# Second attention of a gated decoder: the last weight splits wait for the router's z, VectorE divides the last tile, three up products of the second experts stand in the last pair

## The chip, the cores and the metric

One Trainium2 chip, eight cores. Each core takes 16 of the 128 sequences and runs the whole network on them by itself; nothing is exchanged. A core has TensorE (PE, matrix products into PSUM), VectorE (DVE), ScalarE (ACT), GpSimd (POOL) and SyncE (SP), each with its own in-order queue of instructions, and DMA queues. The metric is the device time of one execution in microseconds (us), that of the slowest core.

## What is computed

x is (128, 64, 128): 128 sequences of 64 tokens with 128 features, so 1024 tokens a core. Four residual blocks follow each other; tanh(g) are scalar gates.

```python
x = x + tanh(g_xattn[0]) * attention_0(layernorm(x), ctx, ctx)          # 16 heads of 8
x = x + tanh(g_ffn[0]) * experts_0(layernorm(x))                        # 32 experts, 8 per token, and a shared one
x = x + tanh(g_xattn[1]) * attention_1(layernorm(x), ctx, mask)         # 16 heads of 64
x = x + tanh(g_ffn[1]) * experts_1(layernorm(x))                        # 8 experts, 2 per token, 512 wide

# attention_1, per head:  softmax(q @ k.T * 64**-0.5) @ v, then @ Wout.T + b_out
# experts_1:
logits = z @ router_w.T;  weights, chosen = softmax(top_k(logits, 2))
out = sum over the two chosen e of weights[e] * (gelu(z @ w1[e].T + b1[e]) @ w2[e].T + b2[e])
```

## The kernel before

It is written engine by engine: each stage is a block in which every engine has a function of its own, and the order of the instructions in these functions is the order in which they run. Engines meet by semaphores: `.then_inc(s, 1)` after an instruction, `wait_ge(s, n)` ahead of another. Between two blocks stands a barrier of all engines. Products in full precision are made as three: a 32-bit operand is split into a rounded high part and a low remainder (names `_hi`, `_lo`), and hi*hi, hi*lo and lo*hi are added up in PSUM.

**The second attention** (`attention_1`, L1053 to L1457) goes over four pairs (i = 0 to 3). A pair is 256 tokens, four sequences, in two tiles t of 128 tokens. For a pair TensorE makes the scores of tile 0 and tile 1 (`score`: two mask products of 512 columns and 64 small ones, L1349, L1359), VectorE takes the maximum and subtracts it (`softmax_shift`, L1164, L1166), ScalarE takes the exponential (L1276), VectorE sums and inverts (`denominators`, L1171, L1173), GpSimd divides in place (`normalize`, L1114, two halves of 512 columns for each tile, semaphore `normed`), TensorE transposes the probabilities (`turn_probs`, L1369), ScalarE copies them out of PSUM (`keep_turned`, L1254), TensorE weighs the values (`weigh_values`, L1381, 64 small products a tile), ScalarE and VectorE split the result (`output_high`, L1262, `o_hi`; `output_low`, L1178, `o_lo`), and TensorE projects it (`output`, L1390 to L1392, 24 products), one pair later. Values, keys and q of the next pair go through three PSUM banks, `work`, in a fixed round; chunks 2 and 3 of the last pair's values are made in the last pair itself and copied by ScalarE.

**What else runs there.** GpSimd loads and splits the weights of the second experts in eight chunks of 1024 columns (`load`, L1119, a DMA; `split`, L1131 the rounded part, L1133 the remainder). Chunks 6 and 7 are split between its divisions of pair 2 and of pair 3; split 6 waits for `chained`, which VectorE raises when the LayerNorm scale of the first 512 tokens is done (L1211). In pair 2 VectorE then normalizes these 512 tokens for the second router (`f1.normalize`, four instructions of L114, tile `z`, semaphore `f1.z_ready`). In the last pair TensorE stands after the first score tile for this z, transposes it (`turn_z`, L145, into the third `work` bank), makes the second score tile, the projection of pair 2 and the router's logits (L162), and goes on to the transposes of the probabilities. VectorE, after the two reciprocals of the last pair, copies the logits (L277), ranks the experts (L182, L183, L189, L192, ... to L289), updates x for pair 2 (L1155) and makes the four `o_lo`.

**The second experts** (`experts_1`, L1460 to L1641) go over two groups n of 512 tokens, and in each over 32 steps q (8 experts of four pieces of 128). Step g = 32n + q makes an up product (three of 512 columns, L1539 to L1541) into one of four PSUM banks `up`, and the down product of step g - 6 (L1522 to L1524). ScalarE takes the Gelu (L1576, `active`) and the high part (L1567); VectorE the low part (L1607) and every fourth high part (L1605). At the start TensorE also transposes the router's weights (L306) and the last attended pair (L1529); VectorE adds that pair to x, takes the LayerNorm of the second 512 tokens among its low parts, and TensorE makes their logits (L162) at step 16.

## Time and profile before

| | us |
|---|---|
| median of 3 runs (373.81 to 374.52) | 373.96 |
| the profiled execution | 374.76 |
| its slowest core (core 1), first to last instruction | 373.0 |
| the other seven cores | 369.3 to 370.9 |
| PE busy on core 1 | 319.7 (86%) |
| DVE busy | 278.7 (75%) |
| ACT busy | 218.3 (59%) |
| POOL busy | 142.1 (38%) |

On core 1 the last pair of the second attention runs from about 244 us to 274.39 us, and the second experts from there to the end. Rows of a timeline tell the start, the time, the engine, the line and the operation with its output and inputs; in brackets stands how long the engine was idle before it and what ended that. A busy time is no bound by itself: what an engine waited for, and who waited for it, says where the time goes. Line numbers are those of the kernel before.

### The profile page before, as it was taken

To read this page: it belongs to the slowest core of one execution; us is meant where nothing else is said; L and a number is where in the kernel's file an instruction comes from. 1 tells how busy PE (TensorE), PEld (TensorE's weight loads), DVE (VectorE), ACT (ScalarE), POOL (GpSimd) and SP (SyncE) were. 2 spreads that over 40 slices of the span, in tenths; PEclk is the share of its full clock that TensorE was granted. 3 is DMA by queue.
4 is the path that set the end of the run, shared out by engine and by line. 5 is a ranking of instruction groups with operands and counts; after the bars stand their busy time and mean duration, and the time that the engine had idled before them with its cause. 6 is when DMAs were issued, how large, how long until landed. Compare 5 with 4: busy or idle time off the path is not lost. (4 is left out here: it accounts for less than half of the span.)

```text
span 373.0 us, 7109 instructions; the slowest of 8 cores (369.3 to 373.0 us)
## 1 busy us (share of the span) xinstructions
PE 319.7 (86%) x2682; PEld 257.1 (69%) x2682; DVE 278.7 (75%) x561; ACT 218.3 (59%) x372; POOL 142.1 (38%) x107
## 2 busy tenths in 40 slices
PE   1648988568999999999988989949599999999994
PEld 0437766446787778676886978838488787888883
DVE  2687769896959856865498949897838898877876
ACT  1676775643574554364475573725647878777780
POOL 3567875450544655353365665672200000000000
PEclk9978989688999999999999999987989999999999
DMA  5920422000000000000410321100008000610000
GB/s 140 300 56 13 118 72 70 0 2 4 0 0 0 3 1 0 2 1 0 114 58 9 109 56 62 59 2 0 2 4 225 2 0 2 188 40 29 2 1 28
DMA packets 7570, 16.51 MB, mean 44 GB/s; under 512 B 2016, under 2 KB 2656, under 8 KB 7536
## 3 DMA queue, kind: packets, MB, share of 16 engines
q1 hardware_dynamic: 5952, 11.80, 10.8%
q0 software_dynamic: 1152, 4.19, 3.9%
q8 instruction: 21, 0.34, 0.4%
q10 hardware_dynamic: 432, 0.07, 0.1%
q14 instruction: 13, 0.11, 0.1%
HBM read 15.50 MB, written 0.56 MB: 43 GB/s over the span
## 5 line engine op out<-in xcount | busy, mean ns | idle before, releaser
L917 POOL TENSOR_TENSOR e_hidden_lo<-e_hidden,e_hidden_hi 128x512 fp32r<-128x512 f32 x32 | 41.6, 1301 | 52.5 <-ACT e_hidden_hi L930 52.3
L1576 ACT ACTIVATE e_active<-e_up,b_sb 128x512 f32<-128x512 f32 x64 | 44.0, 691 | 18.1 <-PE e_up L1541 16.0
L1607 DVE TENSOR_TENSOR e_hidden_lo<-e_active,e_hidden_hi 128x512 fp32r<-128x512 f32 x64 | 43.7, 690 | 13.3 <-ACT e_hidden_hi L1567 11.6
L995 DVE TENSOR_TENSOR e_raised<-e_up,e_gated 128x512 f32<-128x512 f32 (+1 forms) x34 | 23.4, 689 | 21.9 <-PE e_up L845 16.4
L940 ACT ACTIVATE e_gated<-e_gate 128x512 f32<-128x512 f32 (+1 forms) x34 | 20.2, 594 | 24.7 <-PE e_gate L845 24.6
L930 ACT ACTIVATE e_hidden_hi<-e_hidden 128x512 fp32r<-128x512 f32 x34 | 21.3, 628 | 19.4 <-DVE e_hidden L977 19.2
L1567 ACT ACTIVATE e_hidden_hi<-e_active 128x512 fp32r<-128x512 f32 x48 | 30.0, 624 | 0.0
L1539 PE MATMUL e_up<-zT_hi,w_hi 128*128 128x512 f32 x64 | 25.7, 401 | 0.3 <-PEq L1062 0.3
L1540 PE MATMUL e_up<-zT_lo,w_hi 128*128 128x512 f32 x64 | 25.3, 396 | 0.0
L1541 PE MATMUL e_up<-zT_hi,w_lo 128*128 128x512 f32 x64 | 25.3, 395 | 0.0
L1276 ACT ACTIVATE a_probs<-a_probs 128x1024 f32<-128x1024 f32 x8 | 8.5, 1063 | 27.5 <-DVE a_probs L1166 27.5
L719 PE MATMUL a_scores<-a_kz,a_qm 128*128 128x256 f32 x64 | 20.3, 473 | 3.2 <-ACT a_qm L614 3.2
L465 POOL TENSOR_TENSOR a_probs<-a_probs,a_rden 128x1024 f32<-128x1024 f32 x8 | 15.2, 1901 | 17.3 <-DVE a_rden L536 17.3
L977 DVE TENSOR_TENSOR e_hidden<-e_spread,e_raised 128x512 f32<-128x512 f32 x32 | 21.8, 680 | 0.0
L1114 POOL TENSOR_TENSOR a_probs<-a_probs,a_rden 128x512 f32<-128x512 f32 x16 | 16.6, 1063 | 12.0 <-DVE a_rden L1173 11.9
L719 PEld LDWEIGHTS a_scores<-a_kz,a_qm 128*128 128x128 f32 x64 | 14.7, 240 | 6.4 <-ACT a_qm L614 3.9
L1133 POOL TENSOR_TENSOR w_lo<-a_staging,w_hi 128x1024 fp32r<-128x1024 f32 x6 | 14.3, 2386 | 11.3 <-issue 11.3
L843 PE MATMUL e_gate<-zT_hi,w_hi 128*128 128x512 f32 (+1 forms) x34 | 14.4, 422 | 4.7 <-PEq L378 4.7
L470 POOL TENSOR_TENSOR w_lo<-a_staging,w_hi 128x1280 fp32r<-128x1280 f32 x5 | 14.6, 2934 | 0.0
L870 PE MATMUL e_spread<-weightsT,pick 128*128 128x512 f32 x32 | 13.3, 417 | 1.4 <-DVE e_hidden L977 1.4
L1539 PEld LDWEIGHTS e_up<-zT_hi,w_hi 128*128 128x128 f32 x64 | 12.0, 187 | 3.4 <-issue 0.5
L860 PE MATMUL late<-e_hidden_hi,w_hi 128*128 128x512 f32 (+1 forms) x34 | 13.9, 410 | 0.2 <-DVE e_hidden_lo L1036 0.2
(260 smaller groups left out, 972.4 us busy)
## 6 DMA issues: line engine op xcount, KB each, us to landing
a_staging<-in_w_moe POOLq DMA_DIRECT2D x8, 512.0 KB, 4.5
e_spread<-f_rows SPq DMA_DIRECT2D x16, 256.0 KB, 6.6
a_staging<-in_w_moe SPq DMA_DIRECT2D x5, 640.0 KB, 4.8
fa_q<-in_w_attn SPq DMA_DIRECT2D x4, 512.0 KB, 7.4
out<-x_sb SPq DMA_DIRECT2D x2, 256.0 KB, 2.0
x_sb<-in_x SPq DMA_DIRECT2D x1, 384.0 KB, 7.5
ctxT_sb<-in_ctxT SPq DMA_DIRECT2D x1, 384.0 KB, 7.5
a_v_in<-in_v_in SPq DMA_DIRECT2D x1, 320.0 KB, 7.5
```

The lines of the kernel that those rows point to most:

```text
L719: last = pe.matmul(scores[:, t, half, :, b, :], q, kz[:, 2 * t + b, :, :], start=True, stop=True)
L917: pool.tensor_tensor(hidden_lo[:, g % RING, :], hidden[:, g % RING, :], hidden_hi[:, g % RING, :].bitcast(F32), ALU.subtract).then_inc(hid ...
L930: act.activation(hidden_hi[:, g % RING, :], hidden[:, g % RING, :], ACT.Copy, bias=0.0).then_inc(hidden_hi_ready, 1)
L940: act.activation(gated[0:m, g % 2, :], gate[0:m, g % 2, :], ACT.Silu, bias=0.0).then_inc(gated_ready, 1)
L977: dve.tensor_tensor(hidden[:, g % RING, :], spread[:, j % 2, :], raised[:, g % 2, :], ALU.mult).then_inc(hidden_ready, 1)
L995: dve.tensor_tensor(raised[0:m, g % 2, :], up[0:m, g % 2, :], gated[0:m, g % 2, :], ALU.mult).then_inc(raised_ready, 1)
L1539: pe.matmul(up[:, q % 4, :], w_hi, z_hi, start=True, stop=False)
L1540: pe.matmul(up[:, q % 4, :], w_hi, z_lo, start=False, stop=False)
L1541: pe.matmul(up[:, q % 4, :], w_lo, z_hi, start=False, stop=True).then_inc(up_mm, 1)
L1567: act.activation(hidden_hi[:, g % RING, :], active[:, g % 4, :], ACT.Copy, bias=0.0).then_inc(hi_ready, 1)
L1576: act.activation(active[:, q % 4, :], up[:, q % 4, :], ACT.Gelu, bias=s.b1[:, q:q + 1]).then_inc(active_ready, 1)
L1607: dve.tensor_tensor(lo, active[:, g % 4, :], hi.bitcast(F32), ALU.subtract).then_inc(lo_ready, 1)
```

## The change

Three things change, all in the last pair of the second attention and at the start of the second experts.

- Split 6 of GpSimd waits for `f1.z_ready` in place of the second `chained`, which VectorE no longer raises (and the drain ahead of it goes).
- In the last pair GpSimd divides tile 0 alone; VectorE divides tile 1, two instructions right after its second reciprocal, with a semaphore `normed_too` that TensorE waits for.
- The first three up products of the second experts are made in the last pair, into the three `work` banks: one ahead of each tile's transposes and one ahead of the weighing of the values. Each waits until its bank has been read. To that end `work` outlives the attention, and the experts use it as three of their four `up` banks, with a fourth bank, `fourth`.

```diff
         scores = ps("scores", [P, 2, 2, 4 * P])
-        work = ps("work", [P, 3, 512])
+        work = s.work
         late = s.late
...
         v_ready = [sem("v_ready_even"), sem("v_ready_odd")]
-        chained = sem("chained")
+        chained, normed_too = sem("chained"), sem("normed_too")
         scores_mm, shifted, exped, den_ready, normed = (sem("scores_mm"), sem("shifted"), sem("exped"),
...
+        def half_of(t, half):
+            return (probs[:, t, half * 512:half * 512 + 512].rearrange("p (g j) -> p g j", j=S),
+                    rden[:, t, 8 * half:8 * half + 8].unsqueeze(2).broadcast_to([P, 8, S]))
+
         def weights(at, n):
...
             def normalize(i):
-                for t in range(2):
+                for t in range(2 if i < N - 1 else 1):
                     pool.wait_ge(den_ready, 2 * i + t + 1)
                     for half in range(2):
-                        p = probs[:, t, half * 512:half * 512 + 512].rearrange("p (g j) -> p g j", j=S)
-                        r = rden[:, t, 8 * half:8 * half + 8].unsqueeze(2).broadcast_to([P, 8, S])
+                        p, r = half_of(t, half)
                         pool.tensor_tensor(p, p, r, ALU.mult).then_inc(normed, 1)
...
                 if k == 6:
-                    pool.wait_ge(chained, 2)
+                    pool.wait_ge(f1.z_ready, 1)
                     pool.wait_ge(fa.q_mm, 4 * N)
...
                 denominators(i, 1)
+                if last:
+                    for half in range(2):
+                        dve.drain()
+                        p, r = half_of(1, half)
+                        dve.tensor_tensor(p, p, r, ALU.mult).then_inc(normed_too, 1)
                 if i == 0:
...
                     s.ln.scale(dve, 0, 4)
-                    dve.drain().then_inc(chained, 1)
                 if i == 1:
...
                 for half in range(2):
-                    pe.wait_ge(normed, 4 * i + 2 * t + half + 1)
+                    if i == N - 1 and t == 1:
+                        pe.wait_ge(normed_too, half + 1)
+                    else:
+                        pe.wait_ge(normed, 4 * i + 2 * t + half + 1)
                     for c in range(4):
...
                     fa.turn_z(pe, 3, turned)
+                if last:
+                    pe.wait_ge(w_split, 1)
+                    pe.wait_ge(v_ready[1], 2 * N - 1)
+                    s.up_product(pe, 0, 0)
                 turn_probs(i, 0)
+                if last:
+                    pe.wait_ge(v_ready[1], 2 * N)
+                    s.up_product(pe, 0, 1)
                 turn_probs(i, 1)
+                if last:
+                    pe.wait_ge(f1.read_logits, 1)
+                    s.up_product(pe, 0, 2)
                 weigh_values(i, 0)
...
-        up, out_e = ps("up", [P, 4, 512]), ps("out_e", [P, 2, 512])
+        out_e, up_bank = ps("out_e", [P, 2, 512]), s.up_bank
         turned = s.late
...
-        up_mm, active_ready, hi_ready, lo_ready = sem("up_mm"), sem("active_ready"), sem("hi_ready"), sem("lo_ready")
+        up_mm, active_ready, hi_ready, lo_ready = s.up_mm, sem("active_ready"), sem("hi_ready"), sem("lo_ready")
         down_mm, combined, total_ready = sem("down_mm"), sem("combined"), sem("total_ready")
...
                     g = C * n + q
-                    w_hi, w_lo = s.w_hi[:, q * P:(q + 1) * P], s.w_lo[:, q * P:(q + 1) * P]
-                    z_hi, z_lo = s.zT_hi[:, n, :], s.zT_lo[:, n, :]
                     if g > 3:
                         pe.wait_ge(active_ready, g - 3)
-                    pe.matmul(up[:, q % 4, :], w_hi, z_hi, start=True, stop=False)
-                    pe.matmul(up[:, q % 4, :], w_hi, z_lo, start=False, stop=False)
-                    pe.matmul(up[:, q % 4, :], w_lo, z_hi, start=False, stop=True).then_inc(up_mm, 1)
+                    if g > 2:
+                        s.up_product(pe, n, q)
                     if g >= LAG:
...
                         act.wait_ge(lo_ready, g - 3)
-                    act.activation(active[:, q % 4, :], up[:, q % 4, :], ACT.Gelu, bias=s.b1[:, q:q + 1]).then_inc(active_ready, 1)
+                    act.activation(active[:, q % 4, :], up_bank(q), ACT.Gelu, bias=s.b1[:, q:q + 1]).then_inc(active_ready, 1)
                     if g > 0:
...
             experts_0(nc, s, a)
+        s.work = ctx.enter_context(nc.psum_tensor("work", [P, 3, 512], F32))
+        s.up_mm = ctx.enter_context(nc.semaphore("e1_up_mm"))
+
+        def up_bank(q):
+
+            return s.work[:, q % 4, :] if q % 4 < 3 else s.fourth[:, :]
+
+        def up_product(pe, n, q):
+            w_hi, w_lo = s.w_hi[:, q * P:(q + 1) * P], s.w_lo[:, q * P:(q + 1) * P]
+            z_hi, z_lo = s.zT_hi[:, n, :], s.zT_lo[:, n, :]
+            pe.matmul(up_bank(q), w_hi, z_hi, start=True, stop=False)
+            pe.matmul(up_bank(q), w_hi, z_lo, start=False, stop=False)
+            pe.matmul(up_bank(q), w_lo, z_hi, start=False, stop=True).then_inc(s.up_mm, 1)
+
+        s.up_bank, s.up_product = up_bank, up_product
         attention_1(nc, s, a)
+        s.fourth = ctx.enter_context(nc.psum_tensor("fourth", [P, 512], F32))
         experts_1(nc, s, a)
```

GpSimd's queue at the end of the attention, with the semaphores that each instruction waits for (a_probs are the probabilities, a_rden the reciprocals, attn_hi and attn_lo the place of chunks 6 and 7). Before:

```order
L1131 CAST attn_hi<-a_staging 128x1024 [waits a1_w_loaded_even,fa_q_mm,a1_chained]
L1133 TENSOR_TENSOR attn_lo<-a_staging,attn_hi 128x1024
L1131 CAST attn_hi<-a_staging 128x1024 [waits a1_w_loaded_odd,a1_k_mm]
L1133 TENSOR_TENSOR attn_lo<-a_staging,attn_hi 128x1024
L1114 TENSOR_TENSOR a_probs<-a_probs,a_rden 128x512 [waits a1_den_ready]
L1114 TENSOR_TENSOR a_probs<-a_probs,a_rden 128x512
L1114 TENSOR_TENSOR a_probs<-a_probs,a_rden 128x512 [waits a1_den_ready]
L1114 TENSOR_TENSOR a_probs<-a_probs,a_rden 128x512
```

And now, on the same engine and place:

```order
L1134 CAST attn_hi<-a_staging 128x1024 [waits a1_w_loaded_even,fa_q_mm,f1_z_ready]
L1136 TENSOR_TENSOR attn_lo<-a_staging,attn_hi 128x1024
L1134 CAST attn_hi<-a_staging 128x1024 [waits a1_w_loaded_odd,a1_k_mm]
L1136 TENSOR_TENSOR attn_lo<-a_staging,attn_hi 128x1024
L1117 TENSOR_TENSOR a_probs<-a_probs,a_rden 128x512 [waits a1_den_ready]
L1117 TENSOR_TENSOR a_probs<-a_probs,a_rden 128x512
```

The wait of the first split has moved from `chained` to `f1_z_ready`, and two of the four divisions are gone.

VectorE's queue in the last pair, from the second reciprocal on (f_logit are the router's logits). Before:

```order
L1171 TENSOR_REDUCE a_den<-a_probs 128x16 [waits a1_exped]
L1173 RECIPROCAL a_rden<-a_den 128x16
L277 COPY f_logit<-a_work 128x32 [waits f1_logits_mm]
L182 TENSOR_TENSOR larger<-f_logit 128x256
L183 TENSOR_TENSOR equal<-f_logit 128x256
L189 TENSOR_TENSOR equal<-equal,tri_sb 128x256
```

And now:

```order
L1174 TENSOR_REDUCE a_den<-a_probs 128x16 [waits a1_exped]
L1176 RECIPROCAL a_rden<-a_den 128x16
L1203 TENSOR_TENSOR a_probs<-a_probs,a_rden 128x512 x2
L277 COPY f_logit<-work 128x32 [waits f1_logits_mm]
L182 TENSOR_TENSOR larger<-f_logit 128x256
```

The two divisions (L1203) stand between the reciprocal and the whole of the router.

TensorE's queue in the last pair, up to the weighing of the values. Before:

```order
L1337 MATMUL a_work<-attn_hi,cT_hi 128x512
L1338 MATMUL a_work<-attn_hi,cT_lo 128x512
L1339 MATMUL a_work<-attn_lo,cT_hi 128x512
L1398 MATMUL late<-ident_sb,a_yT 128x128 x2
L1369 MATMUL a_scores<-ident_sb,a_probs 128x128 x16
L1381 MATMUL a_scores<-a_pT,a_values 64x64 x64
```

And now, from the same transposes of y (L1398) on, which stay; L1737 to L1739 are the three products of an up product:

```order
L1737 MATMUL work<-zT_hi,w_hi 128x512
L1738 MATMUL work<-zT_lo,w_hi 128x512
L1739 MATMUL work<-zT_hi,w_lo 128x512
L1379 MATMUL a_scores<-ident_sb,a_probs 128x128 x8
L1737 MATMUL work<-zT_hi,w_hi 128x512
L1738 MATMUL work<-zT_lo,w_hi 128x512
L1739 MATMUL work<-zT_hi,w_lo 128x512
L1379 MATMUL a_scores<-ident_sb,a_probs 128x128 x8
L1737 MATMUL work<-zT_hi,w_hi 128x512
L1738 MATMUL work<-zT_lo,w_hi 128x512
L1739 MATMUL work<-zT_hi,w_lo 128x512
L1391 MATMUL a_scores<-a_pT,a_values 64x64 x64
```

Nine products have come in between, each group of three with its waits; in the experts TensorE's first instructions are now the transposes of L306 and the attended pair, and then the up product of step 3.

## Rows read from the trace of the kernel before

**Rows 1.** Cores: span and mean granted TensorE clock.

```profile
core 1: 373.0 us, clock 0.953
```

**Rows 2.** Stages of core 1: PE, PEld, DVE, ACT, POOL busy; PEclk, DMA share, GB/s.

```profile
269.60:274.30 4.70, 4.44 (x24) 4.26 (x24) 0.00 (x0) 0.55 (x2) 0.00 (x0) 0.67 0.00 0
...
296.00:360.00 64.00, 64.00 (x281) 51.41 (x281) 52.45 (x92) 48.08 (x80) 0.00 (x0) 1.00 0.13 38
```

**Rows 3.** Chain of waits that ended last, by time: start, us, what.

```profile
294.02 1.19 DVEq L1616
295.25 1.06 PE late L162 x8
```

**Rows 4.** Timeline of DVE, last pair: start, us, operation [idle before <- releaser].

```profile
245.69 4.46 DVE L114 TENSOR_SCALAR z<-x_sb,ln_mean,ln_rstd 128x128 f32<-128x128 f32 x4
...
254.29 1.22 DVE L1164 TENSOR_REDUCE a_top<-a_scores 128x16 f32<-128x1024 f32 x1 [1.70 <-PE a_scores L1359]
...
260.01 0.25 DVE L1173 RECIPROCAL a_rden<-a_den 128x16 f32<-128x16 f32 x1
260.18 0.13 DVE L277 COPY f_logit<-a_work 128x32 f32<-128x32 f32 x1
...
265.60 0.48 DVE L1155 SCALAR_TENSOR_TENSOR x_sb<-late,gates_sb,x_sb 128x256 f32<-128x256 f32 x1
...
268.19 1.29 DVE L1178 TENSOR_TENSOR a_o_lo<-a_scores,a_o_hi 128x512 fp32r<-128x512 f32 x2 [0.25 <-ACT a_o_hi L1262]
```

**Rows 5.** Timeline of DVE elsewhere: beside GpSimd (first two), without it (last two).

```profile
235.57 3.76 DVE L67 TENSOR_TENSOR ln_mean<-ln_stats 128x4 f32<-128x4 f32 x1
...
244.48 1.29 DVE L1178 TENSOR_TENSOR a_o_lo<-a_scores,a_o_hi 128x512 fp32r<-128x512 f32 x2 [0.25 <-ACT a_o_hi L1262]
...
286.61 1.11 DVE L114 TENSOR_SCALAR z<-x_sb,ln_mean,ln_rstd 128x128 f32<-128x128 f32 x4
...
295.95 0.69 DVE L1617 TENSOR_TENSOR e_total<-e_total,e_part 128x512 f32<-128x512 f32 x1
```

**Rows 6.** Single lines: duration in ns, min/median/max (longest beside GpSimd's division).

```profile
L182 DVE TENSOR_TENSOR larger<-f_logit x2: 426/646/865, 260.4 to 299.3; 128x256 f32<-128x256 f32 x2
...
L183 DVE TENSOR_TENSOR equal<-f_logit x2: 421/841/1261, 261.2 to 299.6; 128x256 f32<-128x256 f32 x2
...
L189 DVE TENSOR_TENSOR equal<-equal,tri_sb x4: 413/424/1108, 80.3 to 302.2; 128x256 f32<-128x256 f32 x4
```

**Rows 7.** Timeline of POOL: a split in pair 2, splits 6 and 7, divisions.

```profile
225.52 2.36 POOL L1133 TENSOR_TENSOR w_lo<-a_staging,w_hi 128x1024 fp32r<-128x1024 f32 x1 [4.60 <-issue]
...
242.92 1.04 POOL L1131 CAST attn_hi<-a_staging 128x1024 fp32r<-128x1024 f32 x1 [3.62 <-DVEq L1211]
...
247.69 2.38 POOL L1133 TENSOR_TENSOR attn_lo<-a_staging,attn_hi 128x1024 fp32r<-128x1024 f32 x1 [0.15 <-issue]
...
258.94 4.41 POOL L1114 TENSOR_TENSOR a_probs<-a_probs,a_rden 128x512 f32<-128x512 f32 x4 [8.87 <-DVE a_rden L1173]
```

**Rows 8.** Timeline of PE: scores of another tile, then the last pair.

```profile
224.90 1.16 PE L1359 MATMUL a_scores<-a_keys,fa_q 64*64 64x64 f32 x64
...
250.30 1.08 PE L145 MATMUL a_work<-ident_sb,z 128*128 128x128 f32 x4 [4.13 <-DVE z L114]
...
252.17 1.99 PE L1359 MATMUL a_scores<-a_keys,fa_q 64*64 64x64 f32 x64
...
267.25 0.27 PE L1381 MATMUL a_scores<-a_pT,a_values 64*64 64x64 f32 x2 [1.17 <-issue]
269.63 0.55 PE L1390 MATMUL late<-a_o_hi,attn_hi 128*128 128x256 f32 x1 [2.10 <-DVE a_o_lo L1178]
...
274.39 0.47 PE L1539 MATMUL e_up<-zT_hi,w_hi 128*128 128x512 f32 x1 [0.32 <-PEq L1062]
```

**Rows 9.** Timeline of ACT, the first two Gelus of the second experts.

```profile
275.36 0.69 ACT L1576 ACTIVATE e_active<-e_up,b_sb 128x512 f32<-128x512 f32 x1 [0.51 <-PE e_up L1541]
...
276.71 0.69 ACT L1576 ACTIVATE e_active<-e_up,b_sb 128x512 f32<-128x512 f32 x1 [0.20 <-PE e_up L1541]
```

## The prediction, before the run

> **What bounds the kernel now.** I read the views from the whole to the place. The cores view first: the profiled execution was 374.76 us, its slowest core (core 1) spans 373.0 us [rows 1], so 1.76 us lie around the span. The median of the runs is 373.96 us, 0.80 us lower; I work out a difference on core 1 and take it from the median. The table by stages [rows 2] says that the second experts are TensorE's own: from 296 to 360 us it is busy 64.00 of 64.00 us at full clock. So whatever starts that stretch earlier comes off the end one for one. The chain of waits [rows 3] tells what releases it: TensorE stands at the second router's products (L162, at 295.25 us) until VectorE's queue has come that far (1.19 us at L1616 is the last piece ahead of it). Before 274.39 us, where the first up product starts [rows 8], everything is the last pair of the attention.
>
> There the timeline of VectorE is the one to follow [rows 4]. Its four z instructions (L114) take 4.46 us from 245.69; the same four take 1.11 us later, when GpSimd does nothing [rows 5]. In those 4.46 us GpSimd is in the splits 6 and 7, from 242.92 to 250.07 [rows 7]. TensorE waits 4.13 us for this z [rows 8]. Then VectorE waits 1.70 us more for the second score tile [rows 4], because TensorE comes out of its wait at a low clock: the 64 score products take 1.99 us where they take 1.16 us elsewhere [rows 8]. From there VectorE hardly stops until the last o_lo at 268.19 (two in 1.29 us, so 269.48), and TensorE, idle for 2.10 us, starts the output projection at 269.63 [rows 4, 8]. VectorE's queue is the path of the last pair.
>
> **The change part by part.**
>
> *The splits behind z.* Split 6 now waits for z instead of the end of the LayerNorm scale. Queued behind it on GpSimd are split 7 and the division of the last pair's first tile. z shrinks from 4.46 to 1.11: **3.35 us** on the path. TensorE, idle since 250.30 - 4.13 = 246.17, then waits 0.8 us and not 4.13, so I take its work at full clock: the score products 1.16 and not 1.99, the z transposes and mask products ahead of them half of 1.87 (250.30 to 252.17), some 2.1 us together. VectorE has 2.44 us of softmax work on the first tile to do meanwhile (250.15 to 254.29 less 1.70). So the **1.70 us** that it waited go too. Everything down to the second reciprocal comes 5.05 earlier: it ended at 260.26 [rows 4], and now at 255.2. The splits take the same 7.15 us (250.07 less 242.92), from z's end at 246.80 plus the 0.14 us that TensorE needed to see it: 246.94 to 254.09. The division of the first tile started at 258.94 [rows 7]; 5.05 earlier is 253.9, and the splits end at 254.1. So it waits 0.2 us for them, where it used to find GpSimd idle for 8.87 us [rows 7]. That idle time covered the splits; it is now used up. VectorE's instructions beside the moved splits read PSUM and at most one tile of SBUF; the two o_lo of that form beside a split took 1.29 us for two [rows 5], as they do at 268.19 without one [rows 4]: nothing for them.
>
> *VectorE divides the last tile.* It removes two of four GpSimd instructions of 4.41/4 = 1.10 us [rows 7] and adds two on VectorE, 128x512 with both operands in SBUF: 0.69 us each by the add at 295.95 [rows 5]. They become ready at 255.2, when GpSimd has begun its second half (254.1 plus 1.10). Operations of VectorE with two SBUF operands stretch beside GpSimd's division: L182 865 ns against 426, L183 1261 against 421, L189 1108 against 413 [rows 6], and L67 even 3.76 us [rows 5]. So I let the first half wait until GpSimd is done: 254.1 + 2.20 = 256.3, a wait of 1.1. The bounds are no wait at all (1.1 less) and both halves stretched as L182 was, to twice their length (1.4 more). I take the full wait, since L67 met the same division and got through only after all of it. With 2 x 0.69 it is **2.5 us added** on VectorE's path, until 257.7. Behind it stands the whole router (copy of the logits to L289), then the update, then all o_lo.
>
> The Trainium skill ("SBUF — State Buffer", section "Who interferes with whom") states that a VectorE instruction with two SBUF inputs and a GpSimd instruction that reads SBUF exclude each other, and that the one issued second blocks fully. That speaks against giving half of a division to VectorE while GpSimd is in the other half; L182 and L67 agree with it [rows 5, 6]. Without the rule the sum below would be 1.1 us better.
>
> *The router runs free of GpSimd.* GpSimd has no third and fourth half now. L182, L183 and L189 lose their stretch: (865 + 1261 + 1108) - (426 + 421 + 413) = 1974 ns, so **1.97 us** come back [rows 6]. The update was at 265.60, 5.42 after the copy at 260.18 [rows 4]; now 257.7 + 5.42 - 1.97 = 261.1. The first o_lo follow; the last two found VectorE waiting 0.25 us for ScalarE [rows 4], which goes, if o_hi is early enough. They start at 268.19 - 265.60 - 0.25 = 2.34 after the update, at 263.5, and end at 264.8 instead of 269.48: **4.7 us**.
>
> *The three up products and their waits.* Each is three products of 512 columns, 64.00 us / 281 = 0.23 us apiece [rows 2], so 0.7 us. On TensorE they stand ahead of the transposes of tile 0 (with a wait for the value chunk that ScalarE copies), of tile 1, and ahead of the weighing of the values (with a wait until VectorE has copied the logits, some 0.2 us after its division). All that follows on TensorE queues behind them, and ScalarE's o_hi and VectorE's o_lo behind that. Before, the last division ended at 258.94 + 4.41 = 263.35 and the weighing, without its stop, at 267.25 + 0.27 - 1.17 = 266.35: 3.0 us [rows 7, 8]. Now the last division ends at 257.7, product 3 lies between and product 2 may push by a few tenths: 257.7 + 3.0 + 0.7 + 0.3 = 261.7. The o_lo of the second tile started 268.19 - 267.52 = 0.67 after the weighing [rows 4, 8]; that is 262.4, and VectorE wants it at 263.5. So the 2.1 us on TensorE are covered by VectorE's router, with 1.1 to spare. The "issue" stop of 1.17 us, which fell on the last two weighing products [rows 8], would use that up if it fell there again.
>
> *What they take off the experts.* TensorE has 2.1 us less to do there. But the chain of rows 3 runs over ScalarE and VectorE. What starts earlier for these: ScalarE no longer waits 0.51 and 0.20 us for the first two up products [rows 9], so its first two Gelus come 0.71 earlier, and VectorE's x update comes as much earlier, since the transposes it needs no longer stand behind a product. I take **0.7 us**; 1.4 us become a wait of TensorE at L162. Bounds: 0 if the start of the stage is held by its barrier, 2.1 if the chain of rows 3 follows TensorE after all. I stand near 0.7 because TensorE has been waiting for VectorE there already, for a moment only.
>
> **Sum.** -3.35 - 1.70 + 2.5 - 1.97 - 0.25 = -4.77 to the output projection, with the rounding above 4.7 to 4.8; -0.7 in the experts: **5.5 us**. The output projection itself keeps its 4.76 us (269.63 to 274.39), since TensorE waits about 3 us ahead of it as before. 374.76 - 5.5 = 369.3 for the profiled execution, 373.96 - 5.5 = **368.5 us** for the median.
>
> **The rivals.**
>
> *All of the 2.1 us counts.* TensorE's full 64.00 of 64.00 speaks for it [rows 2], the wait at L162 against it [rows 3]. It gives 373.96 - 4.8 - 2.1 = 367.1. Chance 0.10.
>
> *The clock takes part of it back.* TensorE's new wait of 1.4 us in the experts could lower its granted clock. It was low after the wait of 4.13 (the scores at 252.17) and in the output projection (0.67) [rows 2, 8]; 4.7 us at 0.67 cost 1.5 us. Before the projection there were two waits, 1.17 and 2.10, so 1.4 alone, in the midst of full work, may not do it. It gives 370.0, or 371.5 with twice that price. Chance 0.12. The other way, an output projection at full clock would give 1.5 us more, 367.0; 0.05.
>
> *Slower: the splits pause.* Between the cast and the subtraction of a split GpSimd once stood 4.60 us [rows 7], for nothing the profile shows. That used to lie under the idle 8.87 us. Now GpSimd's first division stands behind both splits, with no cover left. Two such pauses put it 9.2 us later, to 263.3, and everything behind it: 3.7 us lost after the 5.5, 377.7. It decides from 5.5 us of pauses on. Against it: by the code a load is issued just ahead of that split and none ahead of splits 6 and 7; split 7 paused 0.15 us [rows 7], and both with their casts took no more than 7.15. Chance 0.04.
>
> *It doesn't do what it says.* If z is slow for another reason than the splits, they end at 257.3, just under the first reciprocal, and the division on VectorE costs what the free router returns: only the 0.7 is left, 373.3, within 0.2%. Chance 0.03.
>
> **How the numbers follow.** The forecast has 0.66, with its own bounds: VectorE's halves from no wait to doubled (+1.1, -1.4), the experts 0 to 2.1, the 1.17 us stop in a dear or a free place. That spans 366.3 to 371 for nearly all cases of a gain; the range is 366.4 to 370.9. Faster by over 0.2% (0.75 us, about what a measurement can tell from no change) is all but the last two rivals: 0.93; same 0.03; slower 0.04.
>
> **What would show it.** In the profile of the changed kernel: the four z of the last pair at about 1.1 us, and TensorE's wait for them under 1 us; no wait of VectorE for the second score tile, and those 64 products at 1.2 us; GpSimd's splits starting right after z, its first division within 0.5 us behind their end; the two divisions on VectorE taking some 2.5 us together, the first with a stretch of 1 us; L182 at 0.43; the first product of the experts 4.8 us earlier; and a wait of over 1 us at L162 in the experts. I am wrong if z stays long, if GpSimd reaches its division late, if VectorE waits for o_hi at the end (then TensorE's up products are the bound), or if L162 doesn't wait.

## The result, and the profile after

On the same chip the kernel before took 374.24 us and the changed kernel 368.00 us (medians): ratio 0.9832, 95% interval 0.9811 to 0.9852. The prediction was 368.5 us, a gain of 5.5 us; the gain was 6.24. Here and below a few executions in a slower state of the chip (383 to 397 us) are left out of the medians. The profiled execution of the changed kernel took 368.11 us. Its cores (span, mean granted clock); core 1 answers to [rows 1], core 2 is the slowest:

```profile
core 1: 364.8 us, clock 0.963
core 2: 366.3 us, clock 0.967
```

I compare core 1 with core 1. "The start of z" is that of the first of the four z instructions (L114) in the last pair. VectorE's timeline of the last pair, which answers to [rows 4] (start, us, operation):

```profile
243.85 1.11 DVE L114 TENSOR_SCALAR z<-x_sb,ln_mean,ln_rstd 128x128 f32<-128x128 f32 x4
...
247.42 1.23 DVE L1167 TENSOR_REDUCE a_top<-a_scores 128x16 f32<-128x1024 f32 x1
...
253.15 0.25 DVE L1176 RECIPROCAL a_rden<-a_den 128x16 f32<-128x16 f32 x1
253.49 2.05 DVE L1203 TENSOR_TENSOR a_probs<-a_probs,a_rden 128x512 f32<-128x512 f32 x2
255.46 0.18 DVE L277 COPY f_logit<-work 128x32 f32<-128x32 f32 x1
255.73 0.43 DVE L182 TENSOR_TENSOR larger<-f_logit 128x256 f32<-128x256 f32 x1
...
258.95 0.47 DVE L1158 SCALAR_TENSOR_TENSOR x_sb<-late,gates_sb,x_sb 128x256 f32<-128x256 f32 x1
...
261.21 1.28 DVE L1181 TENSOR_TENSOR a_o_lo<-a_scores,a_o_hi 128x512 fp32r<-128x512 f32 x2
```

z takes 1.11 us, no bracket stands ahead of the second score tile (L1167), and the two divisions (L1203) stand between reciprocal and logits. From the start of z the second reciprocal comes after 9.30 us (14.32 before), the copy of the logits after 11.61 (14.49), the update after 15.10 (19.91). GpSimd, which answers to [rows 7]:

```profile
245.02 1.04 POOL L1134 CAST attn_hi<-a_staging 128x1024 fp32r<-128x1024 f32 x1 [7.57 <-DVE z L114]
246.28 2.40 POOL L1136 TENSOR_TENSOR attn_lo<-a_staging,attn_hi 128x1024 fp32r<-128x1024 f32 x1 [0.22 <-issue]
...
249.83 2.38 POOL L1136 TENSOR_TENSOR attn_lo<-a_staging,attn_hi 128x1024 fp32r<-128x1024 f32 x1 [0.16 <-issue]
252.16 2.05 POOL L1117 TENSOR_TENSOR a_probs<-a_probs,a_rden 128x512 f32<-128x512 f32 x2
```

The splits begin behind z; the division follows them, 0.17 us after the end of the first reciprocal (251.74 + 0.25). TensorE, which answers to [rows 8], and its wait in the experts:

```profile
245.10 0.63 PE L145 MATMUL work<-ident_sb,z 128*128 128x128 f32 x4 [0.88 <-DVE z L114]
...
246.12 1.16 PE L1366 MATMUL a_scores<-a_keys,fa_q 64*64 64x64 f32 x64
...
257.24 2.09 PE L1391 MATMUL a_scores<-a_pT,a_values 64*64 64x64 f32 x128
262.64 0.55 PE L1400 MATMUL late<-a_o_hi,attn_hi 128*128 128x256 f32 x1 [3.31 <-DVE a_o_lo L1181]
...
267.50 0.60 PE L306 MATMUL e_out_e<-ident_sb,f_weights 128*8 128x128 f32 x4 [0.32 <-PEq L1062]
...
287.09 1.06 PE L162 MATMUL late<-f_router,zT 128*128 128x8 f32 x8 [0.34 <-DVE zT_lo L155]
```

And the stages, with the columns of [rows 2]: the output projection, then a stretch of the experts.

```profile
262.64:267.50 4.86, 4.54 (x24) 4.36 (x25) 0.00 (x0) 0.02 (x1) 0.00 (x0) 0.66 0.00 0
287.00:352.00 65.00, 64.91 (x287) 52.28 (x288) 53.34 (x94) 48.61 (x81) 0.00 (x0) 1.00 0.13 37
```

The wait ahead of z's transposes fell from 4.13 to 0.88 us, the 64 scores from 1.99 to 1.16; the weighing runs through without its stop of 1.17 us. The projection still begins at the low level (1.2 GHz; mean 0.66 of full speed) after a wait of 3.31 us. From the start of z to the end of the span it was 127.31 us on core 1 and is 120.95, 6.36 less: 5.15 to the projection's start (23.94, now 18.79), -0.10 in the projection, 1.27 from the experts' entry to their router (L162; 20.86, now 19.59), 0.04 behind it. The spans of core 1 differ by 1.84 us more (245.69, now 243.85), all of it ahead of z; there the cores of one execution differ among themselves, and the medians of z's start over the eight cores, 243.61 before and 244.12 now, show no gain.

### The profile page after: what moved, and what is told of

Same layout as the page of the kernel before. It is cut to its first block and busy times, and to the rows that moved or that the text cites. A ratio compares the mean times of both kernels' runs of the same rounds, so it can differ in the third digit from the quotient of the medians.

```text
span 366.3 us, 7111 instructions; the slowest of 8 cores (363.8 to 366.3 us)
## 1 busy us (share of the span) xinstructions
PE 315.2 (86%) x2682; PEld 253.6 (69%) x2682; DVE 277.6 (76%) x563; ACT 217.4 (59%) x372; POOL 139.9 (38%) x105
## 5 line engine op out<-in xcount | busy, mean ns | idle before, releaser
L1593 ACT ACTIVATE e_active<-work,b_sb 128x512 f32<-128x512 f32 x48 | 32.8, 687 | 13.8 <-PE work L1739 13.0
L719 PE MATMUL a_scores<-a_kz,a_qm 128*128 128x256 f32 x64 | 18.9, 447 | 3.2 <-ACT a_qm L614 3.2
L1737 PE MATMUL work<-zT_hi,w_hi 128*128 128x512 f32 x48 | 19.5, 406 | 0.1
L1738 PE MATMUL work<-zT_lo,w_hi 128*128 128x512 f32 x48 | 19.0, 396 | 0.0
L1739 PE MATMUL work<-zT_hi,w_lo 128*128 128x512 f32 x48 | 19.0, 396 | 0.0
L1136 POOL TENSOR_TENSOR w_lo<-a_staging,w_hi 128x1024 fp32r<-128x1024 f32 x6 | 14.3, 2391 | 10.5 <-issue 10.5
L1117 POOL TENSOR_TENSOR a_probs<-a_probs,a_rden 128x512 f32<-128x512 f32 x14 | 14.2, 1044 | 3.2 <-DVE a_rden L1176 3.2
L844 PE MATMUL e_gate<-zT_lo,w_hi 128*128 128x512 f32 (+1 forms) x34 | 13.8, 407 | 0.0
```

The lines of the kernel that those rows point to most:

```text
L719: last = pe.matmul(scores[:, t, half, :, b, :], q, kz[:, 2 * t + b, :, :], start=True, stop=True)
L1593: act.activation(active[:, q % 4, :], up_bank(q), ACT.Gelu, bias=s.b1[:, q:q + 1]).then_inc(active_ready, 1)
L1737: pe.matmul(up_bank(q), w_hi, z_hi, start=True, stop=False)
L1738: pe.matmul(up_bank(q), w_hi, z_lo, start=False, stop=False)
L1739: pe.matmul(up_bank(q), w_lo, z_hi, start=False, stop=True).then_inc(s.up_mm, 1)
```

## The experiments

All times in one table. Ratios are against the kernel before on the same chip, with 95% intervals. The last three columns are medians over the eight cores of the profiled execution: start of the output projection counted from the start of z, its length (in brackets on how many cores it was 3.4 us, at full clock, 2.4 GHz), and the way from the experts' entry, the start of TensorE's first instruction there, to L162.

| kernel | us | ratio | start | projection | entry to L162 |
|---|---|---|---|---|---|
| before | 374.24 | 1 | 23.58 | 4.88 (0) | 20.88 |
| changed | 368.00 | 0.9832 (0.9811 to 0.9852) | 18.78 | 4.87 (0) | 19.59 |
| only_splits | 369.19 | 0.9865 (0.9847 to 0.9883) | 18.73 | 3.39 (5) | 20.90 |
| only_divide | 374.52 | 0.9999 (0.9987 to 1.0012) | 23.72 | 4.92 (0) | 20.90 |
| only_up | 373.08 | 0.9960 (0.9945 to 0.9975) | 23.58 | 4.15 (4) | 19.91 |
| without_divide | 367.93 | 0.9825 (0.9811 to 0.9840) | 18.63 | 4.54 (2) | 19.94 |
| without_up | 370.12 | 0.9876 (0.9850 to 0.9902) | 18.78 | 5.54 (0) | 20.59 |
| without_splits | 373.82 | 0.9983 (0.9965 to 1.0001) | 23.72 | 4.90 (0) | 19.95 |
| busy_wait_z | 372.86 | 0.9953 (0.9935 to 0.9971) | 21.94 | 4.04 (4) | 20.88 |
| update_first | 366.37 | 0.9775 (0.9748 to 0.9802) | 18.32 | 4.86 (3) | 19.60 |
| update_first_gpsimd | 368.16 | 0.9817 (0.9792 to 0.9843) | 18.46 | 4.06 (4) | 19.95 |
| busy_before_output | 366.21 | 0.9767 (0.9741 to 0.9794) | 18.70 | 3.39 (8) | 19.59 |
| update_first_busy | 365.88 | 0.9758 (0.9734 to 0.9783) | 18.23 | 3.41 (8) | 19.59 |
| one_more_drain | 368.25 | 0.9820 (0.9795 to 0.9845) | 18.79 | 4.77 (2) | 19.95 |

### The parts alone

**only_splits.** Against the kernel before:

```diff
                 if k == 6:
-                    pool.wait_ge(chained, 2)
+                    pool.wait_ge(f1.z_ready, 1)
...
-                    dve.drain().then_inc(chained, 1)
```

> The kernel before with one part of the change: splits 6 and 7 wait for z. GpSimd still divides all four halves of the last pair, the up products stay in the experts. Theory: the whole gain down to the second reciprocal comes from here, 5.0 us earlier as in the changed kernel (z at 1.11 us, no wait of VectorE for the second score tile). GpSimd's first division starts about 0.2 us after it could, so the path loses a few tenths there; the router is stretched as before. The second attention ends 4.7 to 5.0 us earlier, the experts are unchanged: 374.24 - 4.9 = 369.3, bounds 368.9 to 369.8. Rival: the splits now stand ahead of GpSimd's divisions and delay all four of them, and the transfer of a tile to VectorE is what makes the shift affordable; then this kernel gains clearly less, about 3.5 us: 370.7.

Measured 369.19 us: the theory, and not the rival. Every core has z at 1.11 us and the second reciprocal 9.3 us from z's start. The splits alone carry the gain down to the projection (18.73 us from z's start for 23.58).

**only_divide.** The change's hunks of `half_of`, `normalize` and `turn_probs`, and:

```diff
                 denominators(i, 1)
+                if last:
+                    for half in range(2):
+                        dve.drain()
+                        p, r = half_of(1, half)
+                        dve.tensor_tensor(p, p, r, ALU.mult).then_inc(normed_too, 1)
```

> The kernel before with one part: VectorE divides the last tile of the last pair. Splits 6 and 7 stay beside z. Theory: GpSimd is idle when the first reciprocal comes, so its first division is under way earlier than in the changed kernel; VectorE's division costs some 2.1 us behind the second reciprocal (2 x 0.69 and a wait for GpSimd's two halves), and the router behind it gets back 1.9 us: the sum is within 0.3 us of before, 374.2, bounds 373.8 to 374.6. Rival: the last two probability halves reach TensorE earlier (VectorE is done before GpSimd's four halves were) and the second attention's end follows them: 1 to 2 us gain, 372.2 to 373.2.

Ratio 0.9999: the division on VectorE costs what the free router gives back. The logits are copied 16.54 us from the start of z (14.49 before), and yet the projection starts at 23.72 for 23.58 (medians over the cores). The rival falls.

**only_up.** The change's hunks of `up_product`, `up_bank` and the experts, and:

```diff
+                if last:
+                    pe.wait_ge(w_split, 1)
+                    pe.wait_ge(v_ready[1], 2 * N - 1)
+                    s.up_product(pe, 0, 0)
                 turn_probs(i, 0)
+                if last:
+                    pe.wait_ge(v_ready[1], 2 * N)
+                    s.up_product(pe, 0, 1)
                 turn_probs(i, 1)
+                if last:
+                    pe.wait_ge(f1.read_logits, 1)
+                    s.up_product(pe, 0, 2)
```

> The kernel before with one part: the first three up products of the second experts in the last pair. Theory: in the experts the same 1.27 us as in the changed kernel come off between the stage's entry and the router's products (L162). In the last pair the products go under TensorE's waits (it waited for z, for the second score tile's softmax and for the divisions), but before the change the last halves come from GpSimd at 263.35 with the weighing right behind and 2.1 us of idle TensorE left ahead of the output projection, so the third product may cost 0 to 0.7 us. Total 1.27 less 0 to 0.7: 373.0 to 373.7. Rival, all of TensorE's 2.1 us count: 372.1. Rival, the prediction's 0.7 alone: 373.5, told apart by the interval entry to L162 in the trace.

373.08 us, in the expected span. The products cost nothing in the last pair (the projection starts 23.58 us from z as before), but the way to L162 is 0.97 us shorter, neither the expected 1.27 nor 0.7. On four cores the projection ran at full clock, which the expectation didn't have.

### Each part undone

**without_divide.** Against the changed kernel, only_divide's lines taken out:

```diff
-                if last:
-                    for half in range(2):
-                        dve.drain()
-                        p, r = half_of(1, half)
-                        dve.tensor_tensor(p, p, r, ALU.mult).then_inc(normed_too, 1)
```

> The changed kernel with one part undone: GpSimd divides all four halves of the last pair, as before. Theory: the division on VectorE costs 2.14 us between the second reciprocal and the copy of the logits, and gives back 1.93 us in the router behind it: this kernel stands within 0.3 us of the changed one, 368.0, bounds 367.6 to 368.5, with L182, L183 and L189 stretched as before (865, 1261 and 1108 ns). Rival: four halves on GpSimd, starting later for the splits, end 2.2 us after VectorE would be done, and the weighing, the o_hi and o_lo behind it become the bound: slower by 1 us or more, 369 to 370.

367.93 us, not told apart from the changed kernel. With GpSimd dividing all four halves the projection starts 0.15 us earlier, and the way to L162 is 0.35 longer.

**without_up.** Against the changed kernel:

```diff
-                if last:
-                    pe.wait_ge(w_split, 1)
-                    pe.wait_ge(v_ready[1], 2 * N - 1)
-                    s.up_product(pe, 0, 0)
                 turn_probs(i, 0)
...
-                    if g > 2:
-                        s.up_product(pe, n, q)
+                    pe.matmul(up[:, q % 4, :], w_hi, z_hi, start=True, stop=False)
+                    pe.matmul(up[:, q % 4, :], w_hi, z_lo, start=False, stop=False)
+                    pe.matmul(up[:, q % 4, :], w_lo, z_hi, start=False, stop=True).then_inc(up_mm, 1)
```

> The changed kernel with one part undone: the first three up products are back in the experts. In the changed kernel the way from the experts' entry to the router's products (L162) is 19.59 us, before 20.86; in the kernel with only the up products moved it was 19.9, and there VectorE stood 0.42 us (ended by issue) ahead of L104, as it did before (0.37 us) and does not in the changed kernel. Theory: of the 1.27 us the up products are 0.9 to 1.0 and this pause of VectorE is 0.35; here the way is 20.5, the pause stays away, since VectorE's instructions are those of the changed kernel. The second attention keeps its length (VectorE's path). Changed kernel plus 0.9: 368.2 + 0.9 = 369.1, bounds 368.8 to 369.6. Rival: the pause follows the early Gelus; then it is back and the way is 20.86: plus 1.27, 369.5. Rival: the up products cost the last pair as much as they give: equal to the changed kernel, 368.2.

The way to L162 is 20.59, 1.0 more, and VectorE's pause stays away: the split into 0.95 and 0.3 holds. The time missed: 370.12 us, forecast 369.1 and at most 369.6. The projection shows where: it took 4.9 us on two cores and 5.5 to 5.8 on the other six. On these six it stayed at the low level to its end or nearly, where the changed kernel comes to full speed in its course. Why, these rows don't tell.

**without_splits.** Against the changed kernel:

```diff
                 if k == 6:
-                    pool.wait_ge(f1.z_ready, 1)
+                    pool.wait_ge(chained, 2)
...
+                    dve.drain().then_inc(chained, 1)
```

> The changed kernel with one part undone: splits 6 and 7 stand beside z again. Theory: z takes 4.4 us again, TensorE is at a low clock for the second score tile (1.99 us for 64 products) and VectorE waits for it; the second reciprocal is back at 14.3 us from the start of z (9.3 in the changed kernel). The division on VectorE and the free router cancel as in the kernel with the division alone (374.65 beside 374.47), the up products give 1.27 with the output projection at the low clock (wait ahead of it over 3 us): 374.4 - 1.2 = 373.2, bounds 372.7 to 373.7. Rival: with the divisions on GpSimd free earlier, the up products are in the way on TensorE and the o_hi come late: 374.4 or more.

373.82 us, 0.12 above the bounds; the reciprocal is back at 14.3. The up products are worth 0.95 here (the way to L162 is 19.95, in only_divide 20.90) and not the 1.27 that I took; these 0.32 are more than the miss.

### What the causes are

**busy_wait_z.** Against the kernel before:

```diff
                     pe.wait_ge(v_ready[0], 2 * N)
+                    pe.wait_ge(w_split, 1)
+                    for _ in range(16):
+                        pe.matmul(for_experts, s.w_hi[:, 0:P], s.cT_hi[:, 0:512], start=True, stop=True)
                     f1.turn_z(pe, 0, for_experts)
```

> The kernel before, with 16 products of 512 columns of TensorE while it waits for z (into a PSUM bank that is overwritten; 3.7 us at full clock, the wait is 4.13), so that it does not stand idle. z itself stays slow. Theory: VectorE's 1.70 us ahead of the second score tile come from TensorE's clock alone (64 products 1.99 us beside 1.16, the products around them likewise). With TensorE busy they take 1.16 again, VectorE's wait shrinks to under 0.5 us and the second reciprocal comes 1.2 to 1.7 us earlier; the time is 374.4 - 1.5 = 372.9, bounds 372.4 to 373.4. Rival: VectorE's wait is the rest of a queue that z has blocked, not clock: nothing changes, 374.4. Rival: the products of the wait end late and push z's transposes: slower, up to 374.8.

TensorE of core 1:

```profile
244.63 4.00 PE L1423 MATMUL a_work<-cT_hi,w_hi 128*128 128x512 f32 x16
248.82 0.66 PE L145 MATMUL a_work<-ident_sb,z 128*128 128x128 f32 x4 [0.19 <-DVE z L114]
249.23 0.71 PE L1349 MATMUL a_scores<-mask_add,pick 128*128 128x512 f32 x2
249.87 1.16 PE L1359 MATMUL a_scores<-a_keys,fa_q 64*64 64x64 f32 x64
```

z is still slow there (4.53 us), but the scores take 1.16, and the second reciprocal comes 12.67 us after z's start for 14.32: 1.65 us, at 372.86 us. So of the 1.70 us of VectorE's wait [rows 4] all but 0.05 are the price of TensorE's clock after its idle 4.13 us, and z's own 3.35 are another thing.

**update_first.** Against the changed kernel:

```diff
                 if last:
+                    update(i - 1)
                     for half in range(2):
...
-                if i > 0:
+                if 0 < i < N - 1:
                     update(i - 1)
```

> The changed kernel with x's update for pair 2 (L1158, 0.47 us) made right after the second reciprocal, ahead of VectorE's two divisions and the router, where it stood behind both. Theory: VectorE's first division waits about 0.67 us for GpSimd's (2.05 us for two, 0.69 each); the update fills this wait for nothing, so the copy of the logits comes at 11.6 us from z as before or up to 0.2 later and the o_lo 0.3 to 0.5 us earlier; the four o_lo are then bounded by TensorE's weighing and ScalarE's o_hi (o_hi of the second tile, ends at 16.8 us from z). Gain 0.2 to 0.5 us: 367.8, bounds 367.5 to 368.2. Rival: VectorE's update has one operand in PSUM and one in SBUF and is stretched or held by GpSimd's division itself: then it costs as much as it saves, 368.2. Rival, the clock: a wait of TensorE ahead of the output projection under 3 us brings the projection to full clock on all cores (3.36 us instead of 4.86): 366.5.

VectorE of core 2:

```profile
253.90 0.48 DVE L1158 SCALAR_TENSOR_TENSOR x_sb<-late,gates_sb,x_sb 128x256 f32<-128x256 f32 x1
254.48 0.49 DVE L61 BATCH_NORM_STATS2 ln_stats<-x_sb 128x6 f32<-128x128 f32 x2
255.04 1.48 DVE L1204 TENSOR_TENSOR a_probs<-a_probs,a_rden 128x512 f32<-128x512 f32 x2
```

The two divisions take 1.48 us for 2.05 and the projection starts 0.46 us earlier: the mechanism and its size hold. The logits are copied later than expected (12.09 us from the start of z, median, for 11.6 to 11.8), as the statistics move with the update. The time fell below the bounds, to 366.37 us. Three cores have the projection at full clock; five have it at 4.8 to 4.9 us after the same wait of 2.7 us, so a wait under 3 us doesn't bring full clock to all cores, as the rival had it. Of the 1.4 us by which the slowest core is shorter than in the changed kernel (364.9, there 366.3), 0.92 lie ahead of z (its start is at 244.34, there at 245.26), where the edit does nothing. So how much of the lower time is the edit's, one profile can't settle.

**update_first_gpsimd.** The same update in without_divide.

```diff
                 denominators(i, 1)
+                if last:
+                    update(i - 1)
...
-                if i > 0:
+                if 0 < i < N - 1:
                     update(i - 1)
```

> The kernel with x's update first (update_first), but GpSimd divides all four halves of the last pair, as before. Theory: the 0.47 us that update_first gained up to the output projection (18.32 us from the start of z, 18.79 in the changed kernel) come from VectorE's wait for GpSimd's division, which the update and its statistics fill (the two divisions take 1.48 us there, 2.05 in the changed kernel). Without VectorE's division there is no such wait: here the way to the projection is that of the kernel without the division on VectorE, 18.6, and the router is stretched again. The time is that of that kernel, 0.9825 of before, 367.9, bounds 366.9 to 368.6; on that the clock of the projection (3.36 or 4.9 us on a core) decides more than the order. Rival: the update is worth 0.5 in itself, since it takes VectorE's work away from ahead of the o_lo: 18.1 and 367.4 or less.

Here the order is worth 0.17 us (18.63, now 18.46), with VectorE's division 0.46. The fill of VectorE's wait is most of it, a remainder is the order itself. 368.16 us: no gain in the time.

**busy_before_output.** Against the changed kernel, ahead of the last pair's projection:

```diff
             pe.wait_ge(x_new, N - 1)
+            for _ in range(24):
+                pe.matmul(late[:, 0:2 * P], s.w_hi[:, 0:P], s.cT_hi[:, 0:2 * P], start=True, stop=True)
             output(N - 1)
```

> The changed kernel with 24 products of 256 columns of TensorE (into the bank of the output projection, overwritten by it) where it waits 3.3 us for the last o_lo, so that it isn't idle there. They start with x's update, some 15.6 us from the start of z, and take 24 x 0.116 = 2.8 us at full clock, to 18.4; the projection starts at 18.79. Theory: the projection's 4.86 us are the clock (products 0.41 us beside 0.28); with TensorE busy it takes 3.36 on all eight cores. Time 1.4 to 1.5 us below the changed kernel: 368.1 - 1.45 = 366.7, bounds 366.3 to 367.1. Rival: TensorE is at the low clock for its many small products (weighing) and not for the wait; then the 24 products run at 0.21 us, take 5.1 us, end at 20.7, and it is slower by 1.5 us or more: 369.6.

The stages of core 1, the added products and the projection:

```profile
259.60:262.55 2.95, 2.95 (x24) 2.81 (x24) 2.94 (x7) 2.59 (x6) 0.00 (x0) 1.00 0.02 6
262.59:265.99 3.40, 3.08 (x26) 2.90 (x26) 0.00 (x0) 0.02 (x1) 0.00 (x0) 1.00 0.00 0
```

3.39 us (median) and a clock of 1.00 on all eight cores; 366.21 us, just below the bounds. The added products ran at full clock too, so the many small products of the weighing don't lower it.

**update_first_busy.** Both; 19 products. Against update_first:

```diff
             pe.wait_ge(x_new, N - 1)
+            for _ in range(19):
+                pe.matmul(late[:, 0:2 * P], s.w_hi[:, 0:P], s.cT_hi[:, 0:2 * P], start=True, stop=True)
             output(N - 1)
```

> The changed kernel with both: x's update right after the second reciprocal, and 19 products of 256 columns where TensorE waits 2.71 us ahead of the output projection (2.2 us at full clock, from 15.6 to 17.8 us from the start of z; the projection starts at 18.3). Theory: the gains add. In update_first (0.9775 of before, 366.1 beside the 368.1 of the changed kernel) three of eight cores had the projection at full clock (3.36 us) and five at 4.9; here all eight. The slowest core gains up to 1.5 us more: 365.0, bounds 364.6 to 365.7, below both kernels and below update_first. Rival: the products push the projection, since o_lo of the last tile are ready earlier: 366 or more.

The projection starts at 18.23 and takes 3.41 us: both gains are there on each core. 365.88 us, a little above the bounds, and faster than the kernel before and the changed kernel; from busy_before_output (366.21) the times don't tell it apart.

**one_more_drain.** Against the changed kernel:

```diff
                     s.ln.scale(dve, 0, 4)
+                    dve.drain()
```

> The changed kernel with one more instruction on VectorE, a drain, where the change took one away (behind the LayerNorm scale in pair 2). In the changed kernel the way from the experts' entry to L162 is 19.59 us on every core, in the three kernels with the up products and one of the other two parts or none 19.9, and only in these VectorE has a pause of 0.4 us there that nothing in the profile ends but issue (ahead of L104, or one low part earlier where VectorE divides). Theory: the pause hangs on where the instructions stand in VectorE's program, as TensorE's 1.2 us pause ahead of the last two weighing products, which is there in all kernels without the early up products and in none with them. One instruction more puts it back: 19.9, and 0.3 us slower, 368.4. Rival: the pause hangs on the timing of the last pair (z slow or fast): it stays away, 19.6 and 368.1.

VectorE and TensorE of core 1 in the experts:

```profile
276.77 0.69 DVE L1625 TENSOR_TENSOR e_hidden_lo<-e_active,e_hidden_hi 128x512 fp32r<-128x512 f32 x1 [0.43 <-issue]
...
287.35 1.06 PE L162 MATMUL late<-f_router,zT 128*128 128x8 f32 x8 [0.71 <-DVE zT_lo L155]
```

The pause is back, and the way to L162 is 19.93 to 19.96 on the eight cores: 0.36 us hang on one instruction far ahead. The time, 368.25, can't show so little.

## Why the prediction was right, and where it missed

The terms up to the projection, on core 1:

- **z**, 3.35 forecast, 3.35 measured. GpSimd's splits beside z were the cause: only_splits has z at 1.11 with no other edit.
- **The second score tile**, 1.70 forecast, gone; 5.02 to the second reciprocal for the 5.05 forecast. The reason, TensorE's clock, is shown by busy_wait_z (1.65 of the 1.70).
- **VectorE's division**, 2.5 forecast, 2.14 measured (reciprocal to logits 0.17, now 2.31). Its form was right: the first half is held while GpSimd divides (until 252.16 + 2.05 = 254.21; both are through at 253.49 + 2.05 = 255.54). The first took 1.27 us and the second 0.69, a wait of about 0.6 and not 1.1. GpSimd was done 10.36 us from the start of z, for 10.61 forecast (its halves took 1.03 us and not 1.10), which is half of that. The rule cited in the prediction from the Trainium skill ("SBUF — State Buffer", section "Who interferes with whom") agrees with this row, and with update_first, where the wait is over and the two take 1.48.
- **The router**, 1.97 forecast, 1.93 measured (copy to update 5.42, now 3.49); L182 takes 0.43.
- **The o_lo**, 0.25 forecast, 0.33 measured. The sum is 5.15 on core 1 for 4.77; the medians over the cores (23.58, now 18.78) give 4.80.
- **The up products are covered** in the last pair: with and without them the projection starts at 18.78. The stop of 1.17 us, which could have used the cover up, is in none of the kernels with the early products.
- **The output projection keeps its length**: 4.86 for 4.76, after the wait of 3.31 for the forecast 3. The 0.05 rival, full clock there, didn't come on any core of this profile; that it was near, one_more_drain shows on two of eight cores behind the same wait, and only_splits on five.

**The step that failed** is "I take 0.7 us; 1.4 us become a wait of TensorE at L162". The term was 1.27, and the wait 0.34. Two things stood behind it.

First, the sum of ScalarE's two waits [rows 9] was too small for what their removal gives. ScalarE in the changed kernel:

```profile
267.48 0.47 ACT L1586 ACTIVATE e_attended_T<-late,b_out 128x256 f32<-128x256 f32 x1 [5.33 <-PEq L1062]
267.86 0.68 ACT L1593 ACTIVATE e_active<-work,b_sb 128x512 f32<-128x512 f32 x1
268.43 0.57 ACT L313 ACTIVATE f_weights_rows<-e_out_e 8x512 f32<-8x512 f32 x1
268.90 0.67 ACT L1593 ACTIVATE e_active<-work,b_sb 128x512 f32<-128x512 f32 x1
...
270.00 0.66 ACT L1593 ACTIVATE e_active<-work,b_sb 128x512 f32<-128x512 f32 x1
```

Without a wait each instruction starts some 0.1 us before the end of the one ahead (267.48 + 0.47 = 267.95, but 267.86). A removed wait gives its idle time and this overlap: counted from the entry, the first Gelu came after 0.97 us and comes after 0.36, the second after 2.32 and now 1.40. That is 0.92, and 0.95 came off in the kernels with the up products and the pause. VectorE's third low part, which waits for ScalarE, shows it further down, before and after:

```profile
280.15 0.69 DVE L1607 TENSOR_TENSOR e_hidden_lo<-e_active,e_hidden_hi 128x512 fp32r<-128x512 f32 x1 [0.41 <-ACT e_hidden_hi L1567]
```

```profile
272.30 0.69 DVE L1624 TENSOR_TENSOR e_hidden_lo<-e_active,e_hidden_hi 128x512 fp32r<-128x512 f32 x1 [0.38 <-ACT e_hidden_hi L1584]
```

Counted from the entry (274.39 and 267.50) it comes after 5.76 and now 4.80 us, 0.96 earlier.

Second, 0.32 more were no part of this at all: the change shifts VectorE's instructions within its program, and a pause of VectorE is gone, which the kernel before has among the pieces of the LayerNorm:

```profile
285.76 0.16 DVE L104 SCALAR_TENSOR_TENSOR ln_rstd<-ln_step,ln_rstd 128x4 f32<-128x4 f32 x1 [0.37 <-issue]
```

one_more_drain puts it back; without_up has neither products nor pause and is 0.29 shorter than before.

The wait at L162 failed with it. TensorE's up products of steps 3 and 6 and its first down product, before and after:

```profile
277.20 0.40 PE L1539 MATMUL e_up<-zT_hi,w_hi 128*128 128x512 f32 x1
...
279.27 0.39 PE L1539 MATMUL e_up<-zT_hi,w_hi 128*128 128x512 f32 x1
279.95 0.40 PE L1522 MATMUL e_out_e<-e_hidden_hi,w_hi 128*128 128x512 f32 x1
```

```profile
268.20 0.48 PE L1737 MATMUL fourth<-zT_hi,w_hi 128*128 128x512 f32 x1
...
270.71 0.50 PE L1737 MATMUL work<-zT_hi,w_hi 128*128 128x512 f32 x1
...
271.52 0.40 PE L1542 MATMUL e_out_e<-e_hidden_hi,w_hi 128*128 128x512 f32 x1
```

Counted from the entry TensorE is 2.11, 1.67 and 1.54 us ahead. So it gave up 0.57 near the entry, most of it at step 6, which waits for the Gelu that frees its bank (the third Gelu ends at 270.00 + 0.66 = 270.66, step 6 starts at 270.71), and only 1.54 - 1.27 = 0.27 more up to L162. In between it runs without a wait; at L162 it waits 0.34 us for VectorE. The chain ran over ScalarE and VectorE, as the prediction said, but TensorE met it early, at step 6, and only the rest of its lead became a wait at L162.

The rivals: that all of the 2.1 us count didn't come (1.27 did). The clock took nothing in the experts: 1.00 there. The splits paused 0.22 and 0.16 us, not 9. z had no other reason to be slow than the splits (only_splits). The parts add up: 1.35% for the splits and 0.40% for the up products alone, nothing for the division, 1.68% together.

That the time came within 0.5 us of the forecast is in part luck. The forecast took 5.5 us off 373.96; the kernel before has a median of 374.24 now, and 6.24 came off. Of the 0.74 that the sum lacked, 0.57 is the term of the experts, and 0.32 of that the pause, which was in no term. That the projection stayed at the low level on all eight cores wasn't certain either.

## What to carry to other kernels

A wait in the row of one engine can have two causes with a price each: here GpSimd beside z, and TensorE's clock after the wait for it; keeping TensorE busy there tells them apart. A wait ahead of a stretch of products can cost its clock as well as its length, so look for work to put under it, even useless work (busy_before_output, 366.21 us for 368.00). And an edit that only returns elsewhere what it costs can still become a small gain when something is put into the wait that it makes: with VectorE's division the update brings the projection to 18.32 us from the start of z, without it to 18.46.

## What the runs showed of the hardware

- The granted clock of the same stretch differs from core to core in one execution. In one_more_drain TensorE waits 3.31 us ahead of the projection on core 0 and on core 6 alike, with no stop in the weighing ahead of it. On core 0 the first products are at full clock, then it falls, and the projection takes 4.92 us; on core 6 it stays, and the projection takes 3.37:

```profile
262.89 0.35 PE L1401 MATMUL late<-a_o_hi,attn_hi 128*128 128x256 f32 x1 [3.31 <-DVE a_o_lo L1181]
...
263.32 0.28 PE L1401 MATMUL late<-a_o_hi,attn_hi 128*128 128x256 f32 x1
...
263.60 0.42 PE L1403 MATMUL late<-a_o_hi,attn_lo 128*128 128x256 f32 x1
```

```profile
262.50 0.36 PE L1401 MATMUL late<-a_o_hi,attn_hi 128*128 128x256 f32 x1 [3.31 <-DVE a_o_lo L1181]
...
265.15 0.28 PE L1402 MATMUL late<-a_o_lo,attn_hi 128*128 128x256 f32 x1
```

  The Trainium skill ("TensorE: Matmul & The Clock Gate", section "HAM oscillation — how this bites in real kernels") says that a wait for data between stretches can bring the next one back to the low clock. The rows agree that it can, with both outcomes behind equal waits; with no idle time it was full on all cores (busy_before_output).
- Pauses that nothing but issue ends hang on the place in an engine's program; for VectorE one_more_drain shows it. Its pause of 0.4 us stands on all eight cores ahead of L104 in the kernels without VectorE's division; in those with it but with the old split wait, or with one drain more, it stands on all eight one low part earlier; in the others, the changed kernel among them, on none. TensorE's of 0.6 to 1.3 us, always ahead of the last two weighing products, is on five of eight cores before, on six to eight in only_splits, only_divide and without_up, and on none in any kernel with products added further ahead in TensorE's program; that its place decides there too is likely, but no run moved it by itself.
- The Trainium skill ("Runtime: NRT & Kernel Launch", section "Instruction fetch mechanics") says that an engine's instructions are fetched in blocks and that crossing into the next is mostly hidden. No run here shows the fetch itself; if it is the cause, 0.36 us of it were not hidden.
